# Nineteen warm-up matmuls, ten fillers in the prologue, and new step lists for four engines

### What is the reference?

```python
def _L0_gnn_ref(x, adjacency_mask, Wq, Wk, Wv, Wo, bo):
    q = split_heads(x @ Wq)
    k = split_heads(x @ Wk)
    v = split_heads(x @ Wv)
    sim = jnp.einsum('bhid,bhjd->bhij', q, k) * scale
    sim = jnp.where(adjacency_mask[:, None, :, :], sim, neg)
    attn = jax.nn.softmax(sim, axis=-1)
    out = jnp.einsum('bhij,bhjd->bhid', attn, v)
    ...
    return out @ Wo + bo

def _L0_ffn_ref(x, ...):
    normed = (xf - mu) / jnp.sqrt(var + 1e-05) * ln_g + ln_b
    x_attn = normed @ attn_w.T + attn_b + xf
    ...
    h = jax.nn.gelu(jnp.einsum('meti,ehi->meth', tok, fc1_w) + ..., approximate=False)
    y = jnp.einsum('meth,edh->metd', h, fc2_w) + ...
    out = jax.nn.gelu(yf @ next_w.T + next_b, approximate=False)

x = x + _L0_gnn_ref(_layernorm(x, axis=-1), adj, ...)
x = x + _L0_ffn_ref(_layernorm(x, axis=-1), ...)
```

### What was edited?

The lists of steps of PE, ACT, DVE and POOL are new; the queue of transfers is unchanged. The set of steps is the same, but for ten steps "warm" (one 128x512 product on zeros each) in the PE list, between the first turns of x and the first q and k products, and WARM_UP is 19 instead of 12. In the PE list scores (0,0) now stands ahead of the q product of heads 2 and 3 (qk 0,2), and scores (0,1) to (0,4) are placed around it and qk (0,3). In the ACT and DVE lists the first split of the q/k weights goes ahead of the split of x. DVE's normalisation of batch 1 is moved behind the first parts of q and k. Later parts of all lists are reordered too. Five kinds of step have extra waits.

```diff
-WARM_UP = 12
+WARM_UP = 19
 PE_ORDER = [
-    ('xT', 0, 0), ('xT', 0, 1), ('qk', 0, 0), ('qk', 0, 2), ('scores', 0, 0), ('scores', 0, 1),
-    ('qk', 0, 3), ('scores', 0, 2), ('scores', 0, 3), ('v', 0, 0), ('scores', 0, 4), ('scores', 0, 5),
...
+    ('xT', 0, 0), ('warm', 0, 0), ('warm', 0, 0), ('xT', 0, 1), ('warm', 0, 0), ('warm', 0, 0),
+    ('warm', 0, 0), ('warm', 0, 0), ('warm', 0, 0), ('warm', 0, 0), ('warm', 0, 0), ('warm', 0, 0),
+    ('qk', 0, 0), ('scores', 0, 0), ('qk', 0, 2), ('scores', 0, 1), ('scores', 0, 2), ('qk', 0, 3),
+    ('scores', 0, 3), ('scores', 0, 4), ('turn', 0, 0), ('v', 0, 0), ('scores', 0, 5), ('scores', 0, 6),
...
-    ('fc2', 0, 4), ('fc2', 0, 5), ('fc2b', 0, 4), ('fc2b', 0, 5), ('nT', 1, 0), ('fc2', 0, 6),
...
+    ('fc1', 0, 6), ('fc2', 0, 4), ('fc2', 0, 5), ('fc2b', 0, 2), ('fc1', 0, 7), ('fc2b', 0, 3),
+    ('nT', 1, 0), ('nT', 1, 1), ('yT', 1, 0), ('fc2b', 0, 4), ('fc2b', 0, 5), ('attn', 1, 0),
...
 ACT_ORDER = [
-    ('x', 0, 0), ('wqkv', 0, 0), ('x', 0, 1), ('wqkv', 0, 1), ('wqkv', 0, 2), ('k', 0, 0),
...
+    ('wqkv', 0, 0), ('x', 0, 0), ('x', 0, 1), ('k', 0, 0), ('q', 0, 0), ('wqkv', 0, 1),
...
 DVE_ORDER = [
-    ('stats1', 0, 0), ('stats1', 0, 1), ('normx', 0, 0), ('normx', 0, 1), ('wqkv', 0, 0), ('x', 0, 0),
-    ('x', 0, 1), ('stats1', 1, 0), ('stats1', 1, 1), ('normx', 1, 0), ('wqkv', 0, 1), ('normx', 1, 1),
-    ('k', 0, 0), ('q', 0, 0), ('q', 0, 1), ('wqkv', 0, 2), ('mask', 0, 0), ('mask', 0, 1),
...
+    ('stats1', 0, 0), ('stats1', 0, 1), ('normx', 0, 0), ('wqkv', 0, 0), ('normx', 0, 1), ('x', 0, 0),
+    ('x', 0, 1), ('stats1', 1, 0), ('stats1', 1, 1), ('k', 0, 0), ('q', 0, 0), ('wqkv', 0, 1),
+    ('normx', 1, 0), ('mask', 0, 0), ('k', 0, 1), ('q', 0, 1), ('mask', 0, 1), ('wqkv', 0, 2),
...
 def v_products(b, u):
     ps = take_bank("v", b, u)
+    pe.wait_ge(xT_lo_done, at(2, b, u))
...
 def fc2_products(b, j, c_out):
-    if j == 0 and c_out == 0:
+    if j == 0:
         pe.wait_ge(*((masked_done, ALL) if b == 0 else (pT_lo_done, ALL)))
...
 def x_hi(b, u):
+    if b > 0:
+        act.wait_ge(qk_ready, at(QK, b - 1, QK - 1) - 2)
+        act.wait_ge(v_ready, at(2, b - 1, u))
...
+def head_scored(b, h):
+    if b > 0:
+        act.wait_ge(scores_ready, at(TILES, b - 1, QT * h + QT - 1))
...
 def n_hi(b, c):
+    if b > 0:
+        act.wait_ge(a_ready, DC * b)
...
 def a_hi(b, c):
+    if b > 0:
+        act.wait_ge(fc1_ready, HC * b)
```

More of the change, by code:

```diff
@@ L46 @@
 PE_ORDER = [
-    ('xT', 0, 0), ('xT', 0, 1), ('qk', 0, 0), ('qk', 0, 2), ('scores', 0, 0), ('scores', 0, 1),
-    ('qk', 0, 3), ('scores', 0, 2), ('scores', 0, 3), ('v', 0, 0), ('scores', 0, 4), ('scores', 0, 5),
-    ('turn', 0, 0), ('v', 0, 1), ('scores', 0, 6), ('scores', 0, 7), ('xT', 1, 0), ('turn', 0, 1),
-    ('turn', 0, 2), ('scores', 0, 8), ('scores', 0, 9), ('turn', 0, 3), ('xT', 1, 1), ('turn', 0, 4),
-    ('scores', 0, 10), ('scores', 0, 11), ('shift', 0, 0), ('turn', 0, 5), ('scores', 0, 12), ('values', 0, 0),
@@ L52 @@
[L52 to L61, removed]
@@ L62 @@
-    ('turn', 1, 12), ('values', 1, 2), ('turn', 1, 13), ('fc1', 0, 0), ('fc1', 0, 1), ('turn', 1, 14),
[5 rows of a table removed]
-    ('attn', 1, 0), ('attn', 1, 1), ('next', 0, 0), ('nextb', 0, 0), ('next', 0, 1), ('next', 0, 2),
-    ('nextb', 0, 1), ('nextb', 0, 2), ('fc1', 1, 0), ('next', 0, 3), ('fc1', 1, 1), ('nextb', 0, 3),
[4 rows of a table removed]
-    ('next', 1, 2), ('nextb', 1, 0), ('nextb', 1, 1), ('nextb', 1, 2), ('next', 1, 3), ('nextb', 1, 3),
+    ('xT', 0, 0), ('warm', 0, 0), ('warm', 0, 0), ('xT', 0, 1), ('warm', 0, 0), ('warm', 0, 0),
@@ new lines @@
+    ('warm', 0, 0), ('warm', 0, 0), ('warm', 0, 0), ('warm', 0, 0), ('warm', 0, 0), ('warm', 0, 0),
+    ('qk', 0, 0), ('scores', 0, 0), ('qk', 0, 2), ('scores', 0, 1), ('scores', 0, 2), ('qk', 0, 3),
+    ('scores', 0, 3), ('scores', 0, 4), ('turn', 0, 0), ('v', 0, 0), ('scores', 0, 5), ('scores', 0, 6),
+    ('turn', 0, 1), ('scores', 0, 7), ('xT', 1, 0), ('turn', 0, 2), ('scores', 0, 8), ('scores', 0, 9),
+    ('v', 0, 1), ('turn', 0, 3), ('scores', 0, 10), ('scores', 0, 11), ('xT', 1, 1), ('turn', 0, 4),
@@ new lines @@
+    ('scores', 0, 12), ('turn', 0, 5), ('values', 0, 0), ('scores', 0, 13), ('turn', 0, 6), ('turn', 0, 7),
+    ('qk', 1, 0), ('qk', 1, 1), ('scores', 0, 14), ('turn', 0, 8), ('turn', 0, 9), ('scores', 0, 15),
+    ('values', 0, 1), ('scores', 1, 0), ('scores', 1, 1), ('turn', 0, 10), ('turn', 0, 11), ('qk', 1, 2),
+    ('scores', 1, 2), ('scores', 1, 3), ('turn', 0, 12), ('qk', 1, 3), ('scores', 1, 4), ('turn', 0, 13),
+    ('turn', 0, 14), ('values', 0, 2), ('scores', 1, 5), ('scores', 1, 6), ('turn', 0, 15), ('turn', 1, 0),
@@ new lines @@
+    ('shift', 0, 0), ('scores', 1, 7), ('values', 0, 3), ('turn', 1, 1), ('scores', 1, 8), ('scores', 1, 9),
+    ('v', 1, 0), ('turn', 1, 2), ('turn', 1, 3), ('scores', 1, 10), ('wo', 0, 0), ('wo', 0, 1),
+    ('v', 1, 1), ('scores', 1, 11), ('turn', 1, 4), ('turn', 1, 5), ('scores', 1, 12), ('values', 1, 0),
+    ('turn', 1, 6), ('turn', 1, 7), ('scores', 1, 13), ('scores', 1, 14), ('nT', 0, 0), ('nT', 0, 1),
+    ('turn', 1, 8), ('turn', 1, 9), ('values', 1, 1), ('yT', 0, 0), ('turn', 1, 10), ('yT', 0, 1),
@@ L75 @@
+    ('attn', 0, 0), ('turn', 1, 11), ('attn', 0, 1), ('turn', 1, 12), ('turn', 1, 13), ('values', 1, 2),
[7 rows of a table added]
+    ('fc2b', 1, 0), ('nextb', 0, 0), ('fc2', 1, 0), ('next', 0, 1), ('nextb', 0, 1), ('next', 0, 2),
[3 rows of a table added]
+    ('fc2b', 1, 6), ('fc2b', 1, 7), ('next', 1, 0), ('next', 1, 1), ('next', 1, 2), ('nextb', 1, 0),
+    ('nextb', 1, 1), ('nextb', 1, 2), ('next', 1, 3), ('nextb', 1, 3),
 ]
 ACT_ORDER = [
-    ('x', 0, 0), ('wqkv', 0, 0), ('x', 0, 1), ('wqkv', 0, 1), ('wqkv', 0, 2), ('k', 0, 0),
-    ('q', 0, 0), ('q', 0, 1), ('q', 0, 2), ('wsq', 0, 0), ('k', 0, 1), ('q', 0, 3),
@@ L79 @@
[L79 to L100, removed]
@@ L101 @@
-    ('hidden', 1, 7), ('y2', 1, 0), ('y2', 1, 1), ('z', 1, 0), ('z', 1, 1), ('z', 1, 2),
+    ('wqkv', 0, 0), ('x', 0, 0), ('x', 0, 1), ('k', 0, 0), ('q', 0, 0), ('wqkv', 0, 1),
+    ('q', 0, 1), ('wqkv', 0, 2), ('k', 0, 1), ('exp', 0, 0), ('wsq', 0, 0), ('wattn', 0, 0),
+    ('q', 0, 2), ('q', 0, 3), ('exp', 0, 1), ('exp', 0, 2), ('exp', 0, 3), ('split', 0, 0),
+    ('exp', 0, 4), ('k', 0, 2), ('k', 0, 3), ('split', 0, 1), ('v', 0, 0), ('exp', 0, 5),
+    ('exp', 0, 6), ('exp', 0, 7), ('split', 0, 2), ('x', 1, 0), ('v', 0, 1), ('split', 0, 3),
@@ new lines @@
+    ('exp', 0, 8), ('split', 0, 4), ('x', 1, 1), ('split', 0, 5), ('exp', 0, 9), ('exp', 0, 10),
+    ('exp', 0, 11), ('split', 0, 6), ('split', 0, 7), ('second', 0, 0), ('exp', 0, 12), ('q', 1, 0),
+    ('q', 1, 1), ('k', 1, 0), ('split', 0, 8), ('split', 0, 9), ('exp', 0, 13), ('bnext', 0, 0),
+    ('k', 1, 1), ('second', 0, 1), ('exp', 0, 14), ('exp', 0, 15), ('split', 0, 10), ('split', 0, 11),
+    ('q', 1, 2), ('exp', 1, 0), ('exp', 1, 1), ('split', 0, 12), ('exp', 1, 2), ('q', 1, 3),
+    ('o', 0, 0), ('split', 0, 13), ('split', 0, 14), ('exp', 1, 3), ('second', 0, 2), ('k', 1, 2),
@@ new lines @@
+    ('split', 0, 15), ('k', 1, 3), ('split', 1, 0), ('exp', 1, 4), ('second', 0, 3), ('exp', 1, 5),
+    ('split', 1, 1), ('o', 0, 1), ('divide', 1, 3), ('v', 1, 0), ('split', 1, 2), ('exp', 1, 6),
+    ('split', 1, 3), ('exp', 1, 7), ('exp', 1, 8), ('exp', 1, 9), ('v', 1, 1), ('split', 1, 4),
+    ('split', 1, 5), ('divide', 1, 7), ('exp', 1, 10), ('divide', 1, 9), ('exp', 1, 11), ('split', 1, 6),
+    ('split', 1, 7), ('second', 1, 0), ('exp', 1, 12), ('n', 0, 0), ('split', 1, 8), ('divide', 1, 10),
@@ new lines @@
+    ('n', 0, 1), ('yT', 0, 0), ('split', 1, 9), ('split', 1, 10), ('second', 1, 1), ('exp', 1, 13),
+    ('split', 1, 11), ('a', 0, 0), ('o', 1, 0), ('yT', 0, 1), ('exp', 1, 14), ('a', 0, 1),
+    ('split', 1, 12), ('split', 1, 13), ('second', 1, 2), ('exp', 1, 15), ('wsq', 0, 2), ('hidden', 0, 0),
+    ('split', 1, 14), ('split', 1, 15), ('hidden', 0, 1), ('hidden', 0, 2), ('second', 1, 3), ('hidden', 0, 3),
+    ('o', 1, 1), ('hidden', 0, 4), ('hidden', 0, 5), ('hidden', 0, 6), ('hidden', 0, 7), ('n', 1, 0),
@@ L102 @@
+    ('n', 1, 1), ('yT', 1, 0), ('a', 1, 0), ('yT', 1, 1), ('a', 1, 1), ('hidden', 1, 0),
+    ('y2', 0, 0), ('hidden', 1, 1), ('hidden', 1, 2), ('y2', 0, 1), ('hidden', 1, 3), ('hidden', 1, 4),
+    ('z', 0, 0), ('z', 0, 1), ('z', 0, 2), ('hidden', 1, 5), ('hidden', 1, 6), ('hidden', 1, 7),
+    ('y2', 1, 0), ('z', 0, 3), ('y2', 1, 1), ('z', 1, 0), ('z', 1, 1), ('z', 1, 2),
     ('z', 1, 3),
@@ L104 @@
 DVE_ORDER = [
[4 rows of a table removed]
[L109 to L118, removed]
@@ L119 @@
-    ('q', 1, 3), ('mask', 1, 4), ('split', 0, 12), ('mask', 1, 5), ('split', 0, 13), ('invert', 1, 1),
-    ('k', 1, 2), ('mask', 1, 6), ('split', 0, 14), ('invert', 1, 2), ('invert', 1, 3), ('split', 0, 15),
-    ('mask', 1, 7), ('add', 0, 2), ('mask', 1, 8), ('split', 1, 0), ('split', 1, 1), ('invert', 1, 4),
```

(60 more changed lines are left out.)

### What does the profiler show before the change?

One profiled execution on the slowest core, in us unless ns is written; L12 is line 12 of the kernel. 1 busy time (PEld: TensorE's weight loads), 2 busy tenths in 40 slices (PEclk: granted clock), 3 DMA queues, 4 the chain that ended last, 5 costly groups with the idle time before them and its releaser, 6 DMA issues.

```text
span 152.0 us, 2368 instructions; the slowest of 8 cores (151.0 to 152.0 us)
## 1 busy us (share of the span) xinstructions
PE 140.1 (92%) x752; PEld 114.0 (75%) x752; DVE 112.5 (74%) x272; ACT 106.8 (70%) x210; POOL 71.7 (47%) x87
## 2 busy tenths in 40 slices
PE   6459899989999999998799999999989999999992
PEld 2139676688888589897588888889868888888891
DVE  5668899999999999999999928283774914621153
ACT  3044999999999999999598699893016558930441
POOL 2438192775999995585817386069640000000000
PEclk9956999999999999999999999999999999999998
DMA  4989144000000360000000000000000000110004
GB/s 113 245 203 254 49 146 137 0 2 0 0 0 0 58 226 0 0 0 0 4 0 0 0 4 0 2 0 0 2 4 0 0 0 35 37 37 0 0 4 169
DMA packets 6510, 6.58 MB, mean 43 GB/s; under 512 B 481, under 2 KB 6242, under 8 KB 6498
## 3 DMA queue, kind: packets, MB, share of 16 engines
q1 hardware_dynamic: 6498, 6.43, 15.2%
...
## 4 chain that ended last, share of the span: by engine, by line
PE 65%; DVE 16%; issue 9%; POOL 4%; ACT 3%; POOLq 1%; DMA 0%; DVEq 0%; ACTq 0%
PE work_ps L435 23%; PE pT_ps L554 8%; PE pT_ps L610 7%; PE o_ps L569 4%; PE o_ps L568 4%; DVE probs L899 4%; PE score_ps L542 4%; PE score_ps L543 3%; PE score_ps L610 3%; PE work_ps L627 2%; PE work_ps L452 2%; DVE pT_lo L811 2%; DVE wqkv_split L811 2%; POOL x_rows L1030 2%; DVE x_rows L938 2%
## 5 line engine op out<-in xcount | busy, mean ns | idle before, releaser
L1047 POOL TENSOR_TENSOR probs<-probs,inv_total 128x512 f32<-128x512 f32 x26 | 26.7, 1040 | 15.2 <-DVE inv_total L907 15.2
L811 DVE TENSOR_TENSOR wqkv_split<-hid,qk 128x512 fp32r<-128x512 f32 x16 | 11.9, 756 | 17.2 <-ACT qk L663 17.2
L700 ACT ACTIVATE probs<-probs,shift 128x512 f32<-128x512 f32 x32 | 23.1, 726 | 0.1
L811 DVE TENSOR_TENSOR pT_lo<-pT_ps,pT_hi 128x512 fp32r<-128x512 f32 x32 | 21.6, 684 | 0.7 <-ACT pT_hi L663 0.5
L899 DVE CUSTOM_DVE_ANT_0 probs<-score_ps,mask 128x512 f32<-128x512 f32 x32 | 21.5, 680 | 0.1
L554 PE MATMUL pT_ps<-ident,probs 128*128 128x128 f32 x128 | 19.1, 275 | 2.1 <-DVE pT_lo L811 1.2
L554 PEld LDWEIGHTS pT_ps<-ident,probs 128*128 128x128 f32 x128 | 14.9, 141 | 6.9 <-POOL probs L1047 1.9
L663 ACT ACTIVATE pT_hi<-pT_ps 128x512 fp32r<-128x512 f32 x32 | 18.8, 597 | 1.8 <-PE pT_ps L554 1.4
L764 ACT ACTIVATE hid<-work_ps,cols 128x512 f32<-128x512 f32 x16 | 11.0, 686 | 7.4 <-PE work_ps L435 7.3
L663 ACT ACTIVATE qk<-work_ps 64x512 fp32r<-64x512 f32 x24 | 14.3, 594 | 1.9 <-PE work_ps L435 1.4
L542 PE MATMUL score_ps<-qk 128*128 128x512 f32 x32 | 14.1, 442 | 1.0 <-DVE qk L811 0.6
...
## 6 DMA issues: line engine op xcount, KB each, us to landing
...
```

Of the source, the lines that this page charges most:

```text
L700: A(probs[:, i, :], probs[:, i, :], ACT.Exp, bias=shift[:, i:i + 1], scale=-1.0, accum_out=total[:, i:i + 1]).then_inc(exp_done, 1)
L811: V.tensor_tensor(dst, src, f32(hi), ALU.subtract).then_inc(done, 1)
L1047: G.tensor_tensor(probs[:, i, :], probs[:, i, :], inv_total[:, i:i + 1].broadcast_to([P, TOKENS]), ALU.mult).then_inc(probs_done["pool"], 1)
```

### How long did it take before?

| what | value |
|---|---|
| time, median of 3 runs | 153.89 us (153.54 to 154.69) |
| span of the profiled execution, slowest core | 152.0 us (cores 151.0 to 152.0 us) |
| PE (TensorE) busy | 140.1 us, 92% |
| DVE (VectorE) busy | 112.5 us, 74% |
| ACT (ScalarE) busy | 106.8 us, 70% |
| POOL (GpSimd) busy | 71.7 us, 47% |
| chain that ended last, PE's share | 65% |

### What was predicted before the run?

PE, DVE and ACT, each busy 37 to 39 of 40 us from 40 to 80 us, were taken as the bound. Clock 1.0, earlier scores 0.3 and later lists 0.3 sum to 1.6 us: 153.9 to 152.3 us, range 150.9 to 154.4.

### Did it help?

The edit cost 5.4% of the run time.

| | before | after |
|---|---|---|
| time, median | 154.29 us (153.54 to 154.70, 4 runs) | 162.22 us (161.98 to 162.56, 4 runs) |
| ratio, 95% interval | | 1.0535 (1.0499 to 1.0570) |
| span of the slowest core in the profile | 152.0 us | 160.4 us |

A forecast was written before the change was run, and what follows sets the result against it.

The forecast's parts named there:

- Nothing is left to gain but order: From the first scores on, only order can gain: PE, DVE and ACT are busy 37 to 39 us between 40 and 80.
- Net gain 0.3 us: Later lists: perhaps half of some 2.5 us of scattered PE waits goes, some new waits appear, net gain 0.3 us.
- The clock should stay at full speed: Prologue: seven more warm-up products and ten fillers fill PE's holes of 2.0 and 1.5 us, worth about 1.0 us.
- The q and k products start near 10.9 us all the same: Prologue: low part of x comes about 0.5 us earlier, but eight fillers fill the hole, leaving this start unchanged.
- about 0.3 us sooner: Scores (0,0) ahead of qk (0,2): PE idles about 2 us there, but DVE and ACT are fed 0.3 us sooner.
- The way to the other side: Clock falls behind first q and k products, moved q product paid later: 2.5 us, 156.0 us; slower by over 1%: 0.18.

### Why was the prediction wrong?

The forecast was 152.3 us (150.9 to 154.4), faster by 1.6 us from the 153.9 known then; measured were 162.2 us against 154.3, 5.35% slower.

**The main cause.** The new lists set VectorE's instructions on SBUF operands beside GpSimd's weight splits, b_o additions, masks and divisions, and VectorE was held. What its instructions took beyond the shortest of their kind rose from 1.2 to 8.4 us, in an engine that was busy for 60.9 of the 62 us from 18 to 80 us. Two experiments show it. With GpSimd's weight splits and b_o additions cut to 8 columns and no step moved, the stretch from the first scores to the last product fell from 140.4 to 135.2 us, while the old kernel's fell only from 131.0 to 130.8: 5.0 of the 9.3 us that this stretch had grown hang on these instructions. The cut takes away the meetings, but it frees GpSimd's time as well. That the meetings cost was shown apart from that, by two weight splits moved in the old kernel into GpSimd's idle time beside the normalisation: 2.7 us of waiting on VectorE, and 2.6 us in the same stretch.

**The second cause.** The new order of the first 33 us. Put back alone, it takes the stretch from 140.4 to 135.8 us, 4.6 us; with GpSimd cut as above, from 135.2 to 132.8, 2.4 us. The two causes overlap, so the share depends on which is taken back first: with the old order of the first 33 us already in place, cutting GpSimd's work gives only 2.8 us more than it gives the old kernel. In the early order are the masks and divisions that meet VectorE there, the 2.0 us in which PE waits for the first scores, the fall of the clock behind it, and 2 us of VectorE's work that the change moved from ahead of the first scores to behind them. These weren't taken apart.

**What stays open.** The last 2.0 us, 132.8 against 130.8, belong to the later order. In that remainder one meeting stands (the low part of W_attn beside two divisions, 1.0 us over, with PE waiting 0.95 us behind it). What the other 1.0 us are was not tried.

**Step by step.**

- "Nothing is left to gain but order" between 40 and 80 us, as PE, DVE and ACT are busy 37 to 39 of 40 us. The rows were read rightly and half used. A full engine has as little room for a loss as for a gain: what lengthened DVE's work there went to the end nearly one for one, 2.6 us for 2.7.
- "Net gain 0.3 us" for the later lists: this is the step that failed. It took every instruction's duration as fixed and looked only at waits between steps. In its place the later lists cost: with the old order of the first 33 us and all else as changed the kernel took 158.5 us, 4.4 more than the kernel before beside it. The profile of before had the warning. The low part of the FFN's intermediate h, with both inputs in SBUF, had a mean of 756 ns where that of the softmax's turned tiles, with an input in PSUM, had 684, and two of its 16 took 1.3 and 1.2 us instead of 0.67, both beside GpSimd.
- "The clock should stay at full speed", worth 1.0 us: it did stay so up to the first scores, but the size was off. With the warm-up and fillers alone the kernel took 153.9 against 154.1 us, a gain of 0.2% (0.05 to 0.35%). The 1.0 us had been read from two cores of one execution, 151.0 and 152.0 us. Their difference was when their first scores started; from there they took 131.0 and 131.1 us. And 0.35 of it stood already at the start of the first normalisation (6.45 and 6.80 us), ahead of any real product. With the clock full, VectorE's statistics, normalisation and weight split of the prologue ended last, so a faster PE waited longer.
- "The q and k products start near 10.9 us all the same", as the fillers take as long as their hole: this missed too. The hole was gone. The 19 warm-up products ended at 7.8 us (median) and held the first turn by 0.9 us. The q and k products started 0.15 us behind the first low part of x before, and 0.9 to 1.3 us behind it after, when the eight fillers were through; on the median core they started at 11.25 instead of 10.40 us. The low part of x itself started only 0.2 us earlier (medians), not 0.5. In VectorE's list the weights' split had stood ahead of x already, and was only moved ahead of the second normalisation.
- VectorE and ScalarE are fed "about 0.3 us sooner": the first scores came 0.9 us earlier (medians), but because 2 us of VectorE's work, mostly batch 1's normalisation, were put off behind them. That isn't a gain, as VectorE is full from there on.
- The way to the other side was named: idle time behind the first q and k products, a fall of the clock, and the moved q product paid later, 2.5 us. It did happen as told, PE idle 2.01 us and then half clock from 17.8 to 20.5 us. The fall costs about 1 us by the cores that escaped it, and the whole order of the first 33 us 4.6 us, or 2.4 with GpSimd's work cut. The rest of the loss of 7.9 us came by a way that wasn't named.

A theory fell on the way too: that moving the weight splits off the normalisation would give the changed kernel 2 to 4 us. The kernel took 1.4 us more and the stretch behind the first scores 0.2, since the time that VectorE no longer lost there it lost elsewhere: the first low part of h, beside the b_o addition, took 2.22 us instead of 1.80, and 0.67 when nothing meets it.
